# Causal row maxima in an attention core: the mask added by VectorE inside the maximum, fewer and earlier unit loads, another order of the score products

**Trace summary.** The page is one execution under the profiler, slowest core; times in us unless marked ns, Lnnn a source line. Parts: engine busy times, 40 slices in busy tenths (PEclk is TensorE's granted clock), DMA queues, the critical chain, the costliest instruction groups (busy, mean ns, idle before and its releaser), DMA issues. The chain is left out here.

```text
span 4278.2 us, 72695 instructions
## 1 busy us (share of the span) xinstructions
PE 3586.5 (84%) x24820; PEld 1861.5 (44%) x24970; DVE 2673.5 (62%) x4207; ACT 2869.9 (67%) x5382; POOL 1544.5 (36%) x1676
## 2 busy tenths in 40 slices
PE   3888888974999798678888499996699999849998
PEld 2333336741222576223333377773122222337776
DVE  4777755443666744477777744445888998464444
ACT  3577766754888476347777278883488888738887
POOL 0122214741222277312222078883000000008887
PEclk8899987987999799879999599998699999959999
DMA  3010100003331000200100100002000000000000
GB/s 117 9 32 24 32 2 21 0 30 96 53 53 29 21 1 4 89 10 24 32 24 9 45 1 1 0 1 83 22 16 24 17 24 17 23 23 1 0 0 20
DMA packets 83300, 110.40 MB, mean 26 GB/s; under 512 B 25478, under 2 KB 63260, under 8 KB 81764
## 3 DMA queue, kind: packets, MB, share of 16 engines
q1 hardware_dynamic: 82600, 106.30, 9.4%
q0 software_dynamic: 384, 0.08, 0.0%
HBM read 75.89 MB, written 28.93 MB: 25 GB/s over the span
## 5 line engine op out<-in xcount | busy, mean ns | idle before, releaser
L1901 POOL TENSOR_TENSOR f_low<-f_hs,f_high 128x512 fp32r<-128x512 f32 x832 | 1074.1, 1293 | 494.2 <-ACT f_high L1842 456.7
L1884 DVE TENSOR_TENSOR f_hs<-f_h,f_psS 128x512 f32<-128x512 f32 x832 | 572.1, 688 | 693.1 <-ACT f_h L1848 690.3
L1013 DVE TENSOR_REDUCE a_halfmax<-a_row 128x2 f32<-128x1024 f32 (+3 forms) x768 | 702.4, 954 | 260.7 <-PE a_row L845 168.6
L974 ACT ACTIVATE a_prob<-a_st 128x512 f32<-128x512 f32 (+3 forms) x1536 | 653.6, 494 | 168.2 <-PE a_st L910 154.4
L1848 ACT ACTIVATE f_h<-f_psH,f_b 128x512 f32<-128x512 f32 x832 | 573.5, 689 | 269.8 <-PE f_psH L83 269.7
L1013 DVE TENSOR_REDUCE b_halfmax<-b_row 128x2 f32<-128x1024 f32 x512 | 588.5, 1217 | 73.9 <-PE b_row L835 73.9
L974 ACT ACTIVATE b_prob<-b_st 128x512 f32<-128x512 f32 x1024 | 545.0, 600 | 60.8 <-PE b_st L910 44.5
L1842 ACT ACTIVATE f_high<-f_hs 128x512 fp32r<-128x512 f32 x832 | 518.0, 623 | 0.9 <-DVE f_hs L1884 0.9
L81 PE MATMUL f_psY<-f_high,f_W2h 128*128 128x512 f32 x832 | 403.5, 485 | 2.6 <-POOL f_low L1901 2.6
L880 PE MATMUL a_acc<-a_prob,a_V 128*32 128x256 f32 (+3 forms) x4096 | 385.6, 450 | 0.2
L799 POOL TENSOR_SCALAR_AFFINE_SELECT a_prob<-a_prob 128x512 f32<-128x512 f32 x256 | 164.3, 642 | 565.4 <-ACT a_prob L974 565.4
(11 more groups left out here) (360 smaller groups left out, 4838.7 us busy)
## 6 DMA issues: line engine op xcount, KB each, us to landing
a_Q<-scratch_q SPq DMA_DIRECT2D x384, 32.0 KB
f_stage<-in_f_W SPq DMA_DIRECT2D x4, 2304.0 KB
scratch_q<-a_piecesq SPq DMA_DIRECT2D x48, 128.0 KB
scratch_k<-a_piecesk SPq DMA_DIRECT2D x48, 128.0 KB
a_K<-scratch_k SPq DMA_DIRECT2D x64, 96.0 KB
b_Q<-scratch_ql SPq DMA_DIRECT2D x96, 64.0 KB
b_K<-scratch_kl SPq DMA_DIRECT2D x96, 64.0 KB
b_Q<-scratch_q SPq DMA_DIRECT2D x192, 32.0 KB
```

Source lines behind the costliest of these rows:

```text
L974: nc.scalar.activation(prob[:, s % RING_P, j, q0:BW], st[n % ST][:, q0:BW], ACT.Exp, scale=scale).then_inc(st_read, 1)
L1013: nc.vector.tensor_reduce(halfmax[:, v % 2, pr::HG // 2, qt, half], row[n % RS][:, :, 0:width], AX_X, ALU.max).then_inc(row_read, 1)
L1884: nc.vector.tensor_tensor(hs[:, k % RA, :], h[:, k % RA, :], psG[(NE * p + e) % 2][:, :], ALU.mult).then_inc(hs_ready, 1)
L1901: nc.gpsimd.tensor_tensor(low[:, k % RH, :], hs[:, k % RA, :], high[:, k % RH, :].bitcast(F32), ALU.subtract).then_inc(low_ready, 1)
```

**Old kernel.**

| | before |
|---|---|
| time, median of 3 (lowest, highest) | 4276.86 us (4268.08, 4278.99) |
| profiled execution, its time / span | 4280.29 us / 4278.2 us |
| PE busy | 3586.5 us, 84% |
| DVE busy | 2673.5 us, 62% |
| ACT busy | 2869.9 us, 67% |
| POOL busy | 1544.5 us, 36% |
| row maxima, a0 and a1 (L1013, DVE) | 768 reduces, 702.4 us |
| mask matmuls, a0 and a1 (L845, PE) | 2048, 153.83 us |
| mean granted clock of TensorE | 0.902 |

**Computes.**

```python
h = x @ W1 + b1                                  # q, k, v for each head
w = jnp.einsum('bhqd,bhkd->bhqk', q, k) / dk
mask = jnp.tril(jnp.ones((S, S)))
w = jax.nn.softmax(w * mask - (1.0 - mask) * 1e6, axis=-1)
a = jnp.einsum('bhqk,bhkd->bhqd', w, v)
return a @ Wp + bp
```

**Modification.** In causal cores with maxima the four mask matmuls of a diagonal block are gone. A tile row_mask of 128 x 512 holds zeros and, in its last 128 columns, the triangular mask; VectorE adds it and takes the maximum in one `tensor_tensor_reduce` per head, so a diagonal block has two operations instead of one reduce of both heads. The score products of a step come as heads 0 and 2, then 1, then 3, then the value product, with row products behind the first two groups; before, they came as 0 and 2, then 1 and 3, then the value product, with row products behind the first and the last. The value product of a causal core isn't cut in halves any more. A unit of a0, a1 and b1 is loaded by 12 transfers instead of 18, as the copies of a q piece are one broadcast transfer. In the prepare stages two units are loaded instead of four, from the third block on; the others are loaded inside the core. b0 has the same new times of loading, half a unit behind each of four blocks.

```diff
-EARLY = {3: (0, 1), 5: (2, 3)}
-FIRST_UNITS = sum(EARLY.values(), ())
+EARLY = {2: (0, 0), 3: (0, 1), 4: (1, 0), 5: (1, 1)}
...
-def beside_of(steps, rows):
+def beside_of(steps, rows, weights):
-    parts = [(s, part, (BW - q0) * cost) for s, (_, _, q0, _) in enumerate(steps) for part, cost in enumerate((4, 0, 4))]
-    beside = [[[] for _ in range(3)] for _ in steps]
+    parts = [(s, part, (BW - q0) * cost) for s, (_, _, q0, _) in enumerate(steps) for part, cost in enumerate(weights)]
+    beside = [[[] for _ in weights] for _ in steps]
...
     for h in range(2):
-        for first, count in ((0, 3), (3, 2), (5, 1)):
-            r0 = HALF * h + D * first
-            sp.dma_start(A["K"][q][r0:r0 + D * count, :, :],
-                         scratch["k"][u, h, 0:count, :, :, :].rearrange("c d r n -> (c d) r n")).then_inc(loaded[q], 16)
-        for t in range(NTERM):
-            r0 = HALF * h + D * t
-            sp.dma_start(A["Q"][q][r0:r0 + D, :, :], scratch["q"][u, h, Q_TERMS[t], :, :, :]).then_inc(loaded[q], 16)
+        for piece, (first, count) in enumerate(((0, 3), (3, 2), (5, 1))):
+            rows = slice(HALF * h + D * first, HALF * h + D * (first + count))
+            sp.dma_start(A["K"][q][rows, :, :], scratch["k"][u, h, 0:count, :, :, :].rearrange("c d r n -> (c d) r n")).then_inc(loaded[q], 16)
+            sp.dma_start(A["Q"][q][rows, :, :],
+                         scratch["q"][u, h, piece, :, :, :].rearrange("d r n -> d (r n)").unsqueeze(0).broadcast_to([count, D, HG // 2 * S])).then_inc(loaded[q], 16)
...
-                    for u in EARLY[n]:
-                        (load_latent_unit if latent else load_unit)(sp, A, scratch, u, loaded)
+                    u, half = EARLY[n]
+                    if latent:
+                        load_latent_unit(sp, A, scratch, u, loaded, range(half * NTERM // 2, (half + 1) * NTERM // 2))
+                    elif half == 0:
+                        load_unit(sp, A, scratch, u, loaded)
...
-    HEAD_OF = (0, 2, 1, 3)
-    every, early, split_step = beside_of(steps, rows)
+    PARTS = ((0, 2), (1,), (3,), ()) if causal else ((0, 2), (1, 3), ())
+    VALUE = len(PARTS) - 1
+    every, early, split_step = beside_of(steps, rows, (4, 4, 0, 0) if causal else (4, 0, 4))
...
-                if u + 2 < UNITS and u + 2 not in FIRST_UNITS:
-                    sp.wait_ge(pv_done, NS * (u - 1))
+                if u + 2 < UNITS:
+                    if u >= 2:
+                        sp.wait_ge(pv_done, NS * (u - 1))
                     load_unit(sp, A, scratch, u + 2, loaded)
...
                 for h in range(2):
                     at, free = rows_of_head(heads_of(pr)[h], QK_ROWS)
-                    mm = pe.matmul(slot[:, h, 0:width], A["Q"][q][at, free, qt * P:(qt + 1) * P],
-                                   A["K"][q][at, free, half * BW:half * BW + width], start=True, stop=not diagonal)
-                    if not diagonal:
-                        mm.then_inc(row_full, 1)
-                if diagonal:
-                    for of in range(2):
-                        for h in range(2):
-                            at = slice(HALF * h, HALF * (h + 1))
-                            mm = pe.matmul(slot[:, h, width - P:width], C["half_ident"][at, of, :], C["half_mask"][at, of, :], start=False, stop=of == 1)
-                            if of == 1:
-                                mm.then_inc(row_full, 1)
+                    pe.matmul(slot[:, h, 0:width], A["Q"][q][at, free, qt * P:(qt + 1) * P],
+                              A["K"][q][at, free, half * BW:half * BW + width], start=True, stop=True).then_inc(row_full, 1)
...
             def in_halves(s):
-                return len(values[s]) == 1 and steps[values[s][0] % NS][2] < BW // 2
+                return not causal and len(values[s]) == 1 and steps[values[s][0] % NS][2] < BW // 2
...
                 dve.wait_ge(row_full, 2 * n + 2)
-                nc.vector.tensor_reduce(halfmax[:, v % 2, pr::HG // 2, qt, half], row[n % RS][:, :, 0:width], AX_X, ALU.max).then_inc(row_read, 1)
+                if diagonal:
+                    for h in range(2):
+                        on = row[n % RS][:, h, 0:width]
+                        ins = nc.vector.tensor_tensor_reduce(on, on, row_mask[:, BW - width:BW], 1.0, 2 * NEG, ALU.add, ALU.max,
+                                                             halfmax[:, v % 2, heads_of(pr)[h], qt, half:half + 1])
+                    ins.then_inc(row_read, 1)
+                else:
+                    nc.vector.tensor_reduce(halfmax[:, v % 2, pr::HG // 2, qt, half], row[n % RS][:, :, 0:width], AX_X, ALU.max).then_inc(row_read, 1)
```

More of the change, by code:

```diff
@@ L169, in load_unit, with load_latent_unit @@
     for h in range(2):
-        for first, count in ((0, 3), (3, 2), (5, 1)):
-            r0 = HALF * h + D * first
-            sp.dma_start(A["K"][q][r0:r0 + D * count, :, :],
-                         scratch["k"][u, h, 0:count, :, :, :].rearrange("c d r n -> (c d) r n")).then_inc(loaded[q], 16)
-        for t in range(NTERM):
-            r0 = HALF * h + D * t
-            sp.dma_start(A["Q"][q][r0:r0 + D, :, :], scratch["q"][u, h, Q_TERMS[t], :, :, :]).then_inc(loaded[q], 16)
-def load_latent_unit(sp, A, scratch, u, loaded):
+        for piece, (first, count) in enumerate(((0, 3), (3, 2), (5, 1))):
[3 more added lines that the diff above has]
+                         scratch["q"][u, h, piece, :, :, :].rearrange("d r n -> d (r n)").unsqueeze(0).broadcast_to([count, D, HG // 2 * S])).then_inc(loaded[q], 16)
+def load_latent_unit(sp, A, scratch, u, loaded, terms=range(NTERM)):
     q = u % RING_Q
-    for t in range(NTERM):
+    for t in terms:
         for name, dst, piece in (("ql", A["Q"], Q_TERMS[t]), ("kl", A["K"], K_TERMS[t])):
@@ L663, in attention_core @@
         for s in range(NS):
[L664 to L667, removed]
+            for part, heads in enumerate(PARTS):
+                for j in heads:
+                    number("exp", (u, s, j))
                 for kind, b in beside(u, s, part):
@@ L685, in attention_core @@
         accS = sb("accS", [P, 2, BW])
+        if causal:
+            row_mask, row_mask_ready = sb("row_mask", [P, BW]), sem("row_mask_ready")
         if floor:
@@ L700, in attention_core @@
         x_biased = sem("x_biased")
-        NLOAD = 2 * (NTERM + 3)
+        NLOAD = 2 * 2 * 3
         M_LOAD = 16 * 2 * MAX_ROWS
         def probs_ready(u, s):
-            return st_no["exp", (u, s, HEAD_OF[-1])] + 1
+            return st_no["exp", (u, s, HG - 1)] + 1
         def over_units(eng, body):
@@ L903, in body @@
                 for s, (qb, kt, q0, diagonal) in enumerate(steps):
[L904 to L916, removed]
+                    for part, heads in enumerate(PARTS):
+                        for j in heads:
+                            slot = st_slot("exp", (u, s, j))
+                            at, free = rows_of_head(j, QK_ROWS + MAX_ROWS)
+                            pe.matmul(slot[:, q0:BW], A["K"][q][at, free, kt * P:(kt + 1) * P],
+                                      A["Q"][q][at, free, qb * BW + q0:(qb + 1) * BW], start=True, stop=True).then_inc(st_full, 1)
+                        if part == 0 and len(values[s]) > 1:
+                            value_at(u, values[s][0], general)
+                        elif part == 0 and in_halves(s):
+                            value_at(u, values[s][0], general, second=False)
+                        elif part == VALUE and values[s]:
                             value_at(u, values[s][-1], general, first=not in_halves(s))
@@ L967, in body @@
                         act.wait_ge(pv_done, NS * u + s - RING_P + 1)
[L968 to L977, removed]
+                    for part, heads in enumerate(PARTS):
+                        for j in heads:
+                            n = st_no["exp", (u, s, j)]
+                            act.wait_ge(st_full, n + 1)
+                            nc.scalar.activation(prob[:, s % RING_P, j, q0:BW], st[n % ST][:, q0:BW],
+                                                 ACT.Exp, scale=scale).then_inc(st_read, 1)
+                        if part == 0 and s in copies and 2 * u + copies[s] >= 0:
+                            copy_output(2 * u + copies[s])
                         for kind, b in beside(u, s, part):
@@ L1017, in _ @@
             if causal:
+                nc.vector.memset(row_mask[:, 0:BW - P], 0.0).then_inc(row_mask_ready, 1)
+                nc.vector.tensor_copy(row_mask[:, BW - P:BW], C["mask"][:, :]).then_inc(row_mask_ready, 1)
+                dve.wait_ge(row_mask_ready, 2)
                 for ring in range(2):
@@ L1025, in body @@
                 for s, (qb, kt, q0, diagonal) in enumerate(steps):
-                    for part in range(3):
+                    for part in range(len(PARTS)):
                         for kind, b in beside(u, s, part):
@@ L1095, in body @@
             def body(u, q, i):
```

(13 more changed lines are left out.)

**After the run.** Change in run time: +1.2%.

The changed kernel took 4331.24 us (median of 4 runs, 4307.12 to 4340.18) against 4274.3 us of the kernel before in the same comparison: ratio 1.0125, 95% interval 1.0082 to 1.0168. It is slower by 57 us; 4229 us were predicted.

What follows compares the result with a forecast made beforehand. No engine alone bounds the causal cores: VectorE, ScalarE and TensorE wait for each other through row and score slots. From 4277, minus 42 (loads), minus 16 (order), plus 10 (openings) gives 4229 us, range 4165 to 4290.

Steps and rivals of the forecast that it cites:

- The mask matmuls: Causal cores: removing four per diagonal block, 4.9 us a unit overlapping neighbours, counted a third, 1.7 us; not in the sum.
- The new order: Causal cores: splitting heads 1 and 3 around row products fills TensorE's score-slot wait, 0.5 us a unit, 16 us in 32.
- VectorE's price: Diagonal blocks of causal cores: second operation's fixed part plus handing over, 0.25 us on 16 blocks, 4 us a unit.
- the openings: Each causal core's opening, where only row maxima run: some 5 us lost, 10 in all.
- The accumulated maximum: Masked maximum on VectorE in diagonal blocks: 0.1 us allowed for handing it over, within the 0.25 us.
- The loads: Four prepare stages, fewer loads: 15 us on a0, 10 on a1, 10 on b0, 7 on b1, 42 us won.
- The way to the other side: Causal cores: 0.5 us more per diagonal block makes units 33 us, cores lose 80 us, 4315 us; chance slower 0.14.

**Why the prediction was wrong.**

The main cause: with the mask matmuls taken out of a stream that at the same time got a new order of products and a whole value product, TensorE falls to half clock and stays there for up to some 34 us on end, and units take up to 41 us instead of 30.8. The number that shows it: with four matmuls per diagonal block added again whose output is overwritten unused, the changed kernel took 4247.1 us instead of 4331.2, its clock between 200 and 500 us rose from 0.81 to 0.99, and most of its units became 30.6 us. The mask matmuls' absence alone isn't enough: with the old order and the value product cut as before, the kernel without them took 4233.5 us.

- **The mask matmuls, credited as removed work on an engine with idle gaps.** This is the step that failed. Their removal was counted at 1.7 us a unit, had no term in the sum, and was not allowed to cost anything; in the new order with the whole value product it cost 84 us with the masked maximum in place (4331.2 against 4247.6 us with the matmuls back) and 73 us with a single reduce (4283.9 us with no mask at all against 4210.7 with the mask matmuls). The prediction summed durations at a fixed clock. The row for the clock before, 0.95, showed that it already fell at times; its short windows show one dip of some 3 us in each unit.
- **The new order, forecast to gain 0.5 us a unit.** With the mask by matmuls, the new order, the whole value product and the new loads, units take 29.8 us instead of 30.8, and the kernel took 4210.7 us. But the clock rose there from 0.95 to 0.99 as well, 24 us less of 300 at half clock, which could alone give up to 1.2 us a unit (an estimate from the two levels), so it isn't shown that the order filled a wait. With the mask on VectorE, the same order lost 37 to 45 us, depending on whether the value product was cut.
- **The whole value product was given no term.** It cost 53 us in the new order (4331.2 whole, 4278.0 cut) and some 60 in the old (4294.6 and 4233.5), mask on VectorE in all four. In the old order this went hardly through the clock, which was 0.88 against 0.90: TensorE was busy 244 of 300 us instead of 255. The part of the change that looked smallest was of the size of the whole result.
- **VectorE's price, forecast as 0.25 us a diagonal block, with no term in the sum for running units and 10 us for the openings.** By the timeline a block of 512 columns takes 1.39 us (310.64 to 312.03) instead of 1.22, one of 128 columns 0.59 instead of 0.42: 0.17 us, a little less than thought. But it is visible: with matmul masks in both, masked maximum against reduce is 4247.6 against 4210.7 us, 37 us, and a unit 30.6 against 29.8 us, although VectorE is busy only 238 of 300 us. The opening up to the first merged maxima took 25.2 us instead of 24.2 in a0 and 25.5 instead of 24.0 in a1, so 1 to 1.5 us a core and not 5.
- **The accumulated maximum is handed over by an instruction of its own.** The profile has 1024 accumulator reads of 141 ns beside 1024 masked maxima. The Trainium skill, "VectorE: DVE Perf Modes", section "Two Vector instructions with no wait between them", says that an operation which writes out its accumulator is two instructions; the trace agrees, 1024 and 1024.
- **The loads, forecast at 42 us.** Right in kind and undersized: the stretches ahead of the cores are shorter by 58 us, a0's by 11.2 us (15 forecast), those around b0 and a1 by 38.7 (20 forecast, 24.6 of it between the first product of the feed-forward part behind a0 and b0's first exponential), b1's by 8.4 (7 forecast). This is read from the two traces; no run had the loads alone. But in all seven variants with the new loads the stretch between the two causal cores was shorter by 36 to 40 us as well, whatever their order, value product or mask.
- **The way to the other side was named as VectorE becoming the bound.** The kernel went to that side, but not by that way: VectorE was busy 215 of 300 us, as before.
- **Put together from the runs:** 58 us won ahead of the cores and 107 lost in them; the mask change and the loads without the other two parts took 4233.5 us, near the 4229 forecast, but that is luck: the forecast has 16 us for an order that this kernel lacks and only 42 for the loads.

The Trainium skill, "TensorE: Matmul & The Clock Gate", section "What's actually happening", has a gate that gives the array its full or its half clock by how busy it has lately been. This trace shows the two levels (0.50 and 1.00 in short windows). By that rule one would expect a busy stretch to bring the clock back; the windows of the changed kernel show TensorE busy 28.6 of 30 us (206 to 236 us) at a clock of 0.50 throughout, so on this point the page and the trace differ, and the measurement decides. Busy here is the time that records of matmuls cover, with modelled ends; the runs don't show what the gate itself counts.

What stays open is which property of the stream decides. The runs show three things that each shorten the time, with the mask on VectorE: matmuls that nobody uses, a value product cut in halves, the old order. The first moves the clock most (0.81 to 0.99); the cut moves it from 0.81 to 0.86 in the new order and from 0.88 to 0.90 in the old. None tells why one fall ends after 3 us and another after 34, nor for what TensorE waits with a whole value product in the old order. A low mean clock is also not yet a loss: with the mask change alone in the old order the clock was 0.90 against 0.95 before and the units kept 30.3 to 30.9 us, and that kernel was 14 us faster than the one with unused matmuls and a clock of 0.99.

**What to carry to other kernels.**

Before taking matmuls off TensorE because another engine has room, look at its granted clock in windows of a few microseconds: if it dips in every unit, the removed work may be what brings it back, and the gain can turn into half-clock stretches. Judge such a change by the distances between like units, not by busy time, as at half clock an engine looks better used; and try cheap variants of the stream (product cut or whole, another order) one at a time, since each moved this kernel by 37 to 61 us.

**What the runs showed of the hardware.**

- Adding 2048 matmuls whose output is overwritten made a kernel of 4331.2 us take 4247.1, and its clock in a0's core rose from 0.81 to 0.99.
- In the changed kernel TensorE stayed at 0.50 of its clock from 206 to 236 us while its records covered 28.6 us of the 30. The value product of 8 matmuls on 512 columns took 1.94 us at half clock and 1.07 at full. In the kernel before, a dip at 230 us was over by 234.
- The dips can lock into a pattern: in a1's core the units of the changed kernel came at 29.9, 41.1 and 34.8 us, over and over, where the kernel before had 30.8 us nearly each time.
- The masked maximum's record is 714 ns on 512 columns, and the record of its accumulator read, 141 ns, starts together with that of the next operation: two masked maxima with their reads take 1.39 us, one reduce of both heads 1.22.
- A load with a broadcast source took longer to issue: 0.75, 0.67 and 0.42 us for three, two and one copies, where the plain ones took 0.35. A unit's loads in a0's prepare stage went from 6.2 to 6.8 us in 18 issues to 6.5 and 6.9 us in 12, so merging them gained nothing in issue time; the gain is from loading two units there and not four.
